# Gate products with both fp32r parts side by side, the output bias on TensorE, and another order of transfers, start and last groups, in an adaptive-norm block on one core

### Which function is being tuned?

```python
mod = (silu(c) @ wmod).reshape(8, 6, 1, -1)
sa, ca, ga, sb, cb, gb = mod[:, 0], ..., mod[:, 5]
ga = (2 * (ga >= 0) - 1) * maximum(abs(ga), 0.25)     # gb alike
h = layernorm(x) * (1 + ca) + sa
v, gate = split(h @ W_in + b_in, 2)
state_t = sigmoid(A) * state_{t-1} + v_t               # scan over the tokens of a sequence
y = sigmoid(gate) * state * C
x = x + ga * (y @ W_out + b_out)
h = layernorm(x) * (1 + cb) + sb
g = softmax(h @ gate_w + gate_b)                       # 8 experts
w = g * (g >= 0.1); w = w / sum(w)
x = x + gb * sum_e w[:, e] * (h @ expert_w[e] + expert_b[e])
```

### What does the change do?

1. Gate products. The high and low parts of the gate matrix lie side by side in one tile of 16 columns. Each tile of h has two products (high part and low part of h, each with all 16 columns) instead of three; the low with low term, left out before, is now in. VectorE adds the two halves of the logits in a new step, `logit_sum`, which also frees bank_g.
2. Output bias. `biased_input` and the four `gab` steps on VectorE are gone. At the start GpSimd multiplies the row ga by b_out and splits it in three bf16 parts (`gab`); `output_product` ends with a fifth product, bf16, which adds the row to all tiles. VectorE writes its selector in three copies (`picks`).
3. Transfers. SyncE: x_in 1 and W_in ahead of the small vectors; expert weights from SyncE behind x_in 2; the spreading of the expert bias ahead of the third refill. ScalarE's queue keeps the condition and the state bias.
4. Start. The norm of group 1 moves to GpSimd; the modulation columns come in two steps; the guarded gates take three instructions instead of four; `output_product` waits only for the part of w_outg that it uses; gb is copied in four separate steps; other counts of `keep_clock`.
5. Orders. Every engine's order is another one, in the start, the loop (now stages 3 to 10) and the last groups. TensorE's stage becomes: state product of s+2, halves 5, 3, 7 of s, transposition of the parts, of xn2, output product, mixed bias, half 1, logits, transposition of xn1, halves 4, 2, 0, half 6 of s+1, gate product. The bias of the last group goes to bank_a.

```diff
             def logits(g):
...
-                mm(bank_x[:, 0:TE], pick[:, g // per_batch, :], gate_b_parts[:, :], start=True, stop=False)
+                mm(bank_x[:, 0:2 * TE], pick[:, g // per_batch, :], gate_b_x, start=True, stop=False)
                 for j in range(TILES):
-                    cols = bank_x[:, j * experts:(j + 1) * experts]
-                    mm(cols, tile(h2_hi, g % 2, j), gate_w_hi[:, :], start=False, stop=False)
-                    mm(cols, tile(h2_hi, g % 2, j), gate_w_lo[:, :], start=False, stop=False)
-                    last = mm(cols, tile(h2_lo, g % 2, j), gate_w_hi[:, :], start=False, stop=(j == TILES - 1))
+                    cols = bank_x[:, 2 * j * experts:2 * (j + 1) * experts]
+                    mm(cols, tile(h2_hi, g % 2, j), gate_w_x, start=False, stop=False)
+                    last = mm(cols, tile(h2_lo, g % 2, j), gate_w_x, start=False, stop=(j == TILES - 1))
...
+            def logit_sum(g):
+                dve.wait_ge(logit_ready, g + 1)
+                vec.tensor_reduce(
+                    logit_x[:, :, :],
+                    bank_g[:, 0:2 * TE].rearrange("p (j a e) -> p j e a", j=TILES, a=2),
+                    AX.X, ALU.add).then_inc(logit_summed, 1)
...
             def after_logits(g):
-                pe.wait_ge(sub_ready, g + 1)
+                pe.wait_ge(logit_summed, g + 1)
...
             def output_product(g):
...
                 for j in range(TILES):
-                    last = mm(bank_a[:, j * P:(j + 1) * P], tile(y_t, g % 2, j), w_outg[:, b, :],
-                              start=True, stop=True)
-                last.then_inc(o_ready, 1)
+                    mm(bank_a[:, j * P:(j + 1) * P], tile(y_t, g % 2, j), w_outg[:, b, :],
+                       start=(j == 0), stop=False)
+                mm(bank_a[:, :], pick_bf[:, b, :],
+                   gab_parts[:, :].unsqueeze(1).to_broadcast([ROWS, TILES, P]),
+                   start=False, stop=True).then_inc(o_ready, 1)
...
+            def picks(part):
+                dve.wait_ge(ident_ready, 1)
+                dve.wait_ge(zeroed[0], 1)
+                vec.tensor_copy(pick_bf[PART * part:PART * part + batches, :, :], one_hot()) \
+                    .then_inc(picks_ready, 1)
...
-            def biased_input(g):
...
             load(0)
             sp.dma_start(wmod[:, :], wmod_d).then_inc(wmod_in, 16)
-            load_vectors()
             load(1)
             sp.dma_start(w_in[:, :], w_in_d).then_inc(w_in_in, 16)
+            load_columns()
             sp.dma_start(w_out[:, :], w_out_d).then_inc(w_out_in, 16)
             load(2)
+            load_rows()
+            load_experts()
             load(3)
             load_expert_bias()
             refill(0)
             refill(1)
-            refill(2)
             spread_expert_bias()
-            for g in range(3, groups - 1 + 3):
+            for g in range(2, groups - 1 + 3):
```

More of the change, by code:

```diff
@@ L687, in _ @@
+            h2_high(1)
+            weigh(0, 5)
+            h1(3)
+            weigh(0, 6)
+            parts_out(0)
+            exponentials(1)
+            weigh(0, 0)
+            gate(3)
+            weigh(0, 3)
+            second_norm(2)
+            weigh(1, 0)
+            weigh(1, 6)
+            h2_high(2)
+            weigh(1, 3)
+            weigh(1, 5)
+            h1(4)
+            weigh(1, 4)
             weigh(1, 2)
-            parts_out(0)
-            h2_high(2)
-            weigh(1, 0)
+            exponentials(2)
@@ L691, in _ @@
             weigh(1, 1)
-            h1(4)
-            for s in range(2, 13):
-                weigh(s - 1, 4)
-                exponentials(s)
-                weigh(s - 1, 3)
+            gate(4)
+            second_norm(3)
+            weigh(2, 6)
+            h2_high(3)
+            parts_out(1)
+            weigh(2, 5)
+            weigh(2, 3)
+            weigh(2, 1)
+            h1(5)
+            weigh(2, 4)
+            exponentials(3)
+            for s in range(3, 12):
+                weigh(s - 1, 2)
+                weigh(s - 1, 0)
@@ new lines, in _ @@
+            router(2, 3)
+            root(3, 7)
+            router(2, 4)
+            root(3, 6)
+            router(2, 5)
+            negated_mean(3)
+            root(3, 8)
+            router(2, 6)
+            weigh_onto(1, 7, 3)
+            shifts(3)
+            scan(4)
+            router(2, 7)
+            gated(4)
+            x_stats(7, 0)
+            x_stats(6, 2)
+            x_stats(7, 1)
+            x_stats(6, 3)
+            sum_pairs(1, 1)
+            weigh_onto(2, 7, 0)
@@ new lines, in _ @@
+            weigh_onto(2, 7, 1)
+            low_part(3)
+            x_stats(7, 2)
+            weigh_onto(2, 7, 2)
+            first_residual(4)
+            weigh_onto(2, 7, 3)
+            x1_stats(4)
+            logit_sum(3)
+            moments(4)
+            sum_pairs(1, 0)
+            root(4, 0)
+            router(3, 0)
+            root(4, 1)
+            router(3, 1)
+            add_bias(1)
+            root(4, 2)
+            times_gb(1)
+            root(4, 3)
+            result(1)
@@ L1360, in _ @@
-            router(13, 3)
-            router(13, 4)
             root(14, 5)
             root(14, 6)
+            result(11)
+            weigh_onto(12, 7, 1)
+            router(13, 3)
+            root(14, 7)
+            weigh_onto(12, 7, 2)
+            router(13, 4)
+            weigh_onto(12, 7, 3)
+            root(14, 8)
             router(13, 5)
-            negated_mean(14)
-            root(14, 7)
-            root(14, 8)
+            shifts(14)
             router(13, 6)
+            scan(15)
```

907 lines of the change are left out of this document (488 added, 419 removed), and 4 rows, old and new, of the table LAST_HALVES.

### What did one profiled run look like?

How to read it: one execution, slowest core, us unless ns; L and a number is a source line. 1 busy time by engine, 2 the same in 40 slices (tenths; PEclk the granted TensorE clock), 3 DMA queues, 4 the chain that set the end, 5 groups by cost and what they waited for, 6 DMA issues and landing times.

```text
span 224.3 us, 4503 instructions
## 1 busy us (share of the span) xinstructions
PE 208.8 (93%) x1093; PEld 160.8 (72%) x1093; DVE 195.2 (87%) x840; ACT 179.8 (80%) x595; POOL 158.6 (71%) x203
## 2 busy tenths in 40 slices
PE   6988989999999999999999999999999999979940
PEld 5884586877778787868686868687878777757720
DVE  3299997979999999999999999999989898786795
ACT  5322321989899998989898989898989899999940
POOL 7001781578598979797979797979797976784880
PEclk9999996999999999999999999999999999999995
DMA  4910110222001111111111111111010101001013
GB/s 132 238 35 4 47 47 0 59 60 64 22 25 51 47 48 50 47 48 47 50 48 47 48 51 47 47 48 51 0 47 3 47 1 48 3 0 47 3 47 94
DMA packets 20115, 10.35 MB, mean 46 GB/s; under 512 B 1369, under 2 KB 19938, under 8 KB 20090
## 3 DMA queue, kind: packets, MB, share of 16 engines
q1 hardware_dynamic: 18872, 9.54, 15.2%
q10 hardware_dynamic: 1218, 0.53, 0.9%
HBM read 5.81 MB, written 4.26 MB: 45 GB/s over the span
## 4 chain that ended last, share of the span: by engine, by line
PE 74%; DVE 13%; ACT 4%; DMA 3%; issue 3%; SPq 1%; DVEq 0%; ACTq 0%
PE ring L1598 13%; PE ring L1600 12%; PE ring L1599 12%; PE bank_a L1546 6%; PE bank_g L1537 6%; PE bank_v L1530 6%; PE bank_g L1493 4%; DMA x_in<-in_L_attn_x_dram 3%; PE bank_g L1577 3%; PE bank_g L1576 3%; PE bank_g L1575 3%; PE bank_a L1493 3%; ACT z L637 2%; PE bank_v L1531 2%; ACT xn L650 1%
## 5 line engine op out<-in xcount | busy, mean ns | idle before, releaser
L637 ACT ACTIVATE z<-ring,wts 128x128 f32<-128x128 f32 x440 | 122.6, 401 | 1.2 <-PE ring L1600 0.9
L474 POOL TENSOR_TENSOR z<-z 128x512 f32<-128x512 f32 x46 | 59.3, 1292 | 32.4 <-ACT z L637 32.4
L1598 PE MATMUL ring<-expert_w_hi,h_hi 128*128 128x512 f32 x128 | 53.9, 421 | 1.0 <-ACT z L637 1.0
L1600 PE MATMUL ring<-expert_w_hi,h_lo 128*128 128x512 f32 x128 | 50.6, 395 | 0.0
L1599 PE MATMUL ring<-expert_w_lo,h_hi 128*128 128x512 f32 x128 | 50.5, 394 | 0.0
L482 POOL TENSOR_TENSOR z<-z 128x512 f32<-128x512 f32 x31 | 39.4, 1288 | 0.5
L437 POOL TENSOR_TENSOR x_in<-x_in,gab_all 128x512 f32<-128x512 f32 x16 | 20.7, 1295 | 16.0 <-DVE gab_all L804 15.8
L1598 PEld LDWEIGHTS ring<-expert_w_hi,h_hi 128*128 128x128 f32 x128 | 24.5, 191 | 8.8 <-issue 5.3
L453 POOL TENSOR_SCALAR xn<-x_in,neg_mean,rstd 128x128 f32<-128x128 f32 x56 | 24.6, 454 | 7.7 <-DVE rstd L902 6.8
L1599 PEld LDWEIGHTS ring<-expert_w_lo,h_hi 128*128 128x128 f32 x128 | 24.4, 191 | 5.3 <-issue 0.8
L1600 PEld LDWEIGHTS ring<-expert_w_hi,h_lo 128*128 128x128 f32 x128 | 24.2, 189 | 5.6
(11 more groups left out here) (125 smaller groups left out, 428.1 us busy)
## 6 DMA issues: line engine op xcount, KB each, us to landing
x_in<-in_L_attn_x_dram SPq DMA_DIRECT2D x16, 256.0 KB, 2.8
out_dram<-x SPq DMA_DIRECT2D x15, 256.0 KB, 2.3
expert_w<-in_L_ffn_expert_w_dram ACTq DMA_DIRECT2D x2, 256.0 KB, 6.1
wmod<-in_L_wmod_dram SPq DMA_DIRECT2D x1, 384.0 KB, 3.9
expert_b_parts<-b_hi SPq DMA_DIRECT2D x8, 32.0 KB
out_dram<-x SPq DMA_DIRECT2D x2, 128.0 KB, 1.9
w_in<-in_L_attn_W_in_dram SPq DMA_DIRECT2D x1, 128.0 KB, 7.4
expert_b_parts<-b_lo SPq DMA_DIRECT2D x4, 32.0 KB
```

The costliest lines, as they stand in the source:

```text
L474: nc.gpsimd.tensor_tensor(z[:, g % 2, t, 0:4, :], z[:, g % 2, t, 0:4, :], z[:, g % 2, t, 4:8, :], ALU.add).then_inc(folded[t], 1)
L637: last = nc.scalar.activation(z[:, g % 2, t, e, :], bank_k[:, (e % 4) * P:(e % 4 + 1) * P], ACT.Copy, scale=wts[:, g % 2, t, e:e + 1])
L1598: mm(bank_k[:, :], hi, expert_w_hi[:, cols], start=True, stop=False)
L1600: mm(bank_k[:, :], lo, expert_w_hi[:, cols], start=False, stop=True).then_inc(e_ready[k], 1)
```

### How fast was the old version?

| | |
|---|---|
| time, median of 3 runs | 226.14 us (225.55 to 227.24) |
| time of the profiled execution | 226.16 us |
| its span, first to last instruction | 224.3 us |
| PE busy | 208.8 us, 93% of the span |
| DVE busy | 195.2 us, 87% |
| ACT busy | 179.8 us, 80% |
| POOL busy | 158.6 us, 71% |
| PE weight loads busy | 160.8 us, 72% |
| TensorE clock, mean | 0.982 of 2.4 GHz |
| HBM | 45 GB/s over the span |

### What was expected?

TensorE was taken to set the loop's pace, VectorE and ScalarE close behind. Loop 1.9, start 1.0 and end 0.3 sum to 3.2 us off 226.16, giving 222.96, forecast 222.9 us; range 219.5 to 228.0.

### Faster or slower?

The changed kernel took 220.34 us, the median of four executions (216.91 to 221.99), against 225.85 for the kernel before in the same session. The profiled execution is one of these two long ones: 221.99 us, span 219.8. Two later sessions gave 0.980 (0.972 to 0.988) and 0.976 (0.969 to 0.983). So the gain is 2 to 4%, some 4.5 to 8 us; the forecast was 3.3 us.

The account below looks back on a forecast made before the run.

Parts of the forecast that it names:

- Gate products: TensorE, each group: nine small matmuls instead of thirteen, 16 columns costing the same 0.112 us as 8; saves 0.45 us.
- Bias product: TensorE, each group: the added bf16 product of 512 columns costs 0.25 us, with ends 0.23 and 0.32.
- Nothing hides it: TensorE, each group: the bias product's 0.25 us counts in whole, since TensorE is the full engine.
- TensorE's period, 11.36: Loop stage: the period TensorE asks for falls to about 11.36 us, net 0.20 us less per group.
- VectorE's waits, "partly stay": Loop stage: of VectorE's 0.52 us of waits, beside 11.11 of work, part stays; period 11.42, gain 0.15 per stage.
- rival C: VectorE's pair sums run into GpSimd; decides from 0.25 us a stage; 228.6 to 231 us in all; chance 0.13.
- Start: Ahead of the loop: earlier second input slab and fewer filler matmuls give 1.0 us, ends 3.5 and -1.
- End: Last groups, VectorE's chain from 212.67 us: 0.3 us less, ends 1.5 less and 1.0 more.
- A: Rival, loop and start: TensorE's saving of 0.20 a stage and an early start both come through; 220.2 us; chance 0.15.
- B: Rival, loop: VectorE becomes the bound at the old period, 11.57 us in full stages; 225.2 us in all; chance 0.22.
- D: Rival, TensorE: merged gate product no cheaper, 16 columns costing 0.15 us; period 11.72, 226.8 us in all; chance 0.05.

Follow-up runs that it names:

- experiment 3: The kernel before with the merged gate products alone, logit sum on VectorE: 218.42 us, ratio 0.972, stage 11.17 us.
- experiment 4: The changed kernel with the bf16 output bias product left out: 218.22 us, ratio 0.973, stage 11.06 us.
- experiment 2: The changed kernel with three gate products of 8 columns per tile again in place of two of 16: 226.72 us, ratio 1.011, stage 11.45 us.
- experiment 12: The changed kernel with GpSimd's low part of the expert matrices behind group 1's norm and last four clears behind the gate bias: 214.45 us, ratio 0.953.
- experiment 9: The kernel before with merged gate products, TensorE's second transposes and ScalarE's second norm earlier, VectorE's shift ahead of its scan: 251.69 us, ratio 1.120, stage 13.84.
- experiment 13: The changed kernel with only GpSimd's low part of the expert matrices moved, behind the norm of group 1: 216.78 us, ratio 0.963.

### Why was the prediction wrong in size?

The direction was right, and the forecast, 222.9, lay 2.6 us above the median; but by the ratio the gain was up to twice and more of the 3.3 us forecast. That the median came so near is in part luck: the loop gave 5.5 us where some 1.7 had been counted between the same scans, and in the profiled execution the start took 1.7 of them back. Step by step:

*Gate products.* 0.45 forecast; 0.39 and 0.40 measured by undoing and by doing it alone; in the timeline the gate products take 0.44 less in experiment 3 and 0.49 less in the changed kernel. Right, and as much as the whole change brings to the total (experiment 3).

*Bias product.* 0.25 forecast from the nearest rows, with 0.23 as the lower end; 0.21 measured on TensorE, and 0.00 on the stage, since VectorE holds it (experiment 4). "Nothing hides it" was the mistake, not the price.

*TensorE's period, 11.36*: the step that failed on TensorE's side. It was the old period less 0.20. It is 11.0 (experiment 2). 0.04 is the bias product, and 0.08 the gate products, of which thirteen take 1.37 us in their new place (experiment 2) and 1.45 before. Most of the rest is time that I had counted as work. Two rows of TensorE before, and ScalarE's second normalisation:

```profile
111.09 1.13 PE L1546 MATMUL bank_a<-w_outg,y_t 128*128 128x128 f32 x8
112.26 0.63 PE L1493 MATMUL bank_g<-ident,xn 128*128 128x128 f32 x4
```
```profile
110.42 1.69 ACT L650 ACTIVATE xn<-x,shift,rstd 128x128 f32<-128x128 f32 x4
```

The output products hold TensorE for 1.17 us here, 1.10 to 1.17 over the loop, and for 0.81 without the bias product in experiment 4. The transposes behind them start 0.15 us after the normalisation that they read has ended (112.11); it is 0.14 to 0.15 in each of the six stages between 100 and 160 us. So some 0.3 us of each stage was a wait, inside a busy share of 100% and with no bracket. Less than that was won, because other intervals grew, the second transposes from 0.38 to 0.50. That the new order removed this wait is not shown: in experiment 3, with the old order, the output products take 0.97, so half of it went without any reordering.

*VectorE's waits, "partly stay": the term that was mis-sized most.* I added 11.11 of work and 0.52 of waits, and chose 11.42 between the ends. The work was right (a stage of 11.05, with about 0.09 of rival C in it), and the waits went to nothing. The stage is VectorE's work with its short gaps: 0.51 gained in place of 0.15. Between scans 4 and 15 that is 5.5 us in place of 11 x 0.15 = 1.7, 3.8 us of difference. VectorE's waits before were what TensorE's longer stage left over; to carry them into the sum was the mistake. Experiment 3 gives 11.17 with the old order and nearly the same VectorE work (10.99 us busy a stage), and no bracket, so the waits went with the merge alone.

*Start.* 1.0 less forecast; 1.7 more to 1.4 less came. Group 0 was normalised at 10.15 us (10.5 to 11 forecast), scanned at 16.12 (15), its router ended at 39.6 (37.5), and that of group 1 at 54.6 (51.5 to 52). I had seen the lock at 30 us and not asked where GpSimd's moved instructions would stand: the low part and four clears in one piece beside the gate bias, 3 us. Experiment 12 gives it back, 2.5 us at the full clock and up to 5.6 with the fallen clock.

*End.* 0.3 forecast, 0.3 to 0.7 measured.

*Rivals.* A had the size for the wrong reason: TensorE's saving and an early start. B's mechanism came, VectorE full, at 11.05 in place of 11.57. C came at about 0.09 us a stage in the changed kernel, below its deciding point of 0.25, and at 1.65 in experiment 9. D is out: 16 columns cost what 8 do.

### What carries over to other kernels?

Where two engines are within half a microsecond of each other, take each engine's work without its waits as its bound, and the largest of them as a first estimate of the stage; it came out 0.05 to 0.2 us too low here (11.05 in the changed kernel, 11.17 in experiment 3 with 10.99 of VectorE's work). Undo and redo a change's largest part alone: here one part gave 0.40 of the stage's 0.51 us, and parts of the order lost 1 to 4 us a stage when torn from the rest. Read a busy share of 100% by the starts: one that follows another engine's end by the same 0.15 us in every stage has most likely waited for it. An order written by hand holds only as a whole: before an instruction is moved, look at what its input is queued behind, and at what stands on GpSimd beside VectorE's instructions with two SBUF inputs.

### What did the runs show of the hardware?

A clear on GpSimd, which only writes, holds a VectorE cast of 8x32 elements until it ends: 1.74 us and 0.68 us in place of 0.17. It doesn't hold VectorE's residual, with one PSUM and one SBUF input: 0.69 us at 28.04 beside clears that run from 28.00 to 29.92 (experiment 12). Nor does it hold a subtraction with two SBUF inputs: 0.14 us at 27.37 beside clears that run from 26.37 to 28.29 (experiment 13), where GpSimd's subtraction, which reads, had held the same one to 1.40 us in the changed kernel. Who gets through first can differ between executions of one kernel: the cast of 8x1024 elements at 2.48 us took 0.89, 4.29 and 0.89 us.
The Trainium skill, "SBUF — State Buffer", section "Who interferes with whom", has both the cast and the residual: a cast whose operands meet the conditions can take both port pairs and then contends with GpSimd, while an instruction with at most one SBUF input, outside those modes, doesn't. The rows agree with it.

A bf16 product of 512 columns costs TensorE 0.21 us in the stage (1.34 - 1.13, experiment 4) and 0.22 to the next start ahead of small products (27.62 to 27.84, experiment 12), where an fp32r product of as many columns costs 0.23. In the changed kernel its own start is 0.03 us ahead of the next one, so a single interval misleads. And the same 2 us wait of TensorE, at 32 to 34 us, was followed by the lower clock in two profiled executions of the changed kernel and by the full one in a third.
